# Building the row lists of a mixture-of-experts layer in quarters, and reordering the work around them

### Which function is being tuned?

```python
v = jnp.clip(x @ v_w + v_b, -V_MAX, V_MAX)
a = (-2.0 + v).astype(jnp.complex64) - 1j
G = bk_green_diag(a)                       # two recurrences along the sequence
feats = jnp.stack([G.real, G.imag], axis=-1)
logits = x @ gate_w + gate_b
probs = jax.nn.softmax(logits, axis=-1)
topv, topi = jax.lax.top_k(probs, K)       # K = 2 of 8 experts
topv = topv / jnp.sum(topv, axis=-1, keepdims=True)
comb = jnp.sum(topv[..., None] * jax.nn.one_hot(topi, E, dtype=x.dtype), axis=2)
h = jax.nn.gelu(jnp.einsum('bnd,edf->bnef', x, w1) + b1)
y = jnp.einsum('bnef,efd->bned', h, w2) + b2
ffn_out = jnp.einsum('bne,bned->bnd', comb, y)
feats_c = jnp.clip(feats, -FEAT_CLAMP, FEAT_CLAMP)
spec_out = feats_c @ out_w + out_b
return ffn_out + bk_scale * spec_out
```

### What was edited?

`where`, both halves of `carry` and `pick` are built for one quarter of the choices after another, so that the products of a quarter wait for that quarter alone. The selections for the recurrence (`vtok`, `vsel`) and their products move from ahead of the choices to behind the list operands, and two constants are prepared earlier. The row numbers to fetch are computed in one instruction from the bank and released to the gather; the row numbers to write follow under a semaphore of their own. The constant products go from 24 ahead of the list products to 14 ahead of them and 4 behind the recurrence's products.

```diff
 GpSimd, tile loop:
+                if t == 0:
+                    pool.wait_ge(s["targets_ready"], 1)
                 pool.wait_ge(s["y2_ready"], 2 + t + 1)
 TensorE, behind the rank products:
+            keep_clock(bank[3], 14)
+            per = 2 * SLOTS // CUTS
+            for n in range(2 * SLOTS):
+                if n % per == 0:
+                    pe.wait_ge(s["pick_ready"], n // per + 1)
+                last = nc.tensor.matmul(bank[6][:, 0:2 * TILES], pick[:, n, :], carry[:, n].rearrange("p c t -> p (c t)"),
+                                        start=n == 0, stop=n == 2 * SLOTS - 1)
+            last.then_inc(s["lists_psum"], 1)
+
             pe.wait_ge(s["v_ready"], 1)
...
             last.then_inc(s["v_psum"], 1)
-
-            keep_clock(bank[3], 24)
-            per = 2 * SLOTS // CUTS
-            pe.wait_ge(s["carry_ready"], 1)
-            for n in range(2 * SLOTS):
-                if n % per == 0:
-                    pe.wait_ge(s["pick_ready"], n // per + 1)
-                last = nc.tensor.matmul(...)
-            last.then_inc(s["lists_psum"], 1)
+            keep_clock(bank[3], 4)
 VectorE, list operands:
-            ch.done(V.tensor_tensor(where[:, :, :], lohi_f[:, 1, :]..., C("steps")..., ALU.is_equal))
-            ch.sync()
-            V.tensor_tensor(carry[:, :, 0, :], where[:, :, :], C("code")..., ALU.mult)
-            V.tensor_tensor(carry[:, :, 1, :], where[:, :, :], wk..., ALU.mult).then_inc(s["carry_ready"], 1)
-            per = 2 * SLOTS // CUTS
-            for n in range(CUTS):
-                V.tensor_tensor(pick[:, per * n:per * (n + 1), :], ..., ALU.is_equal).then_inc(s["pick_ready"], 1)
+            per = 2 * SLOTS // CUTS
+            weight = wk[:, :, :].rearrange("p k s -> p (k s)")
+            for n in range(CUTS):
+                at = slice(per * n, per * (n + 1))
+                V.tensor_tensor(where[:, at, :], lohi_f[:, 1, at]..., C("steps")..., ALU.is_equal).then_inc(s["where_ready"], 1)
+                dve.wait_ge(s["where_ready"], n + 1)
+                V.tensor_tensor(carry[:, at, 0, :], where[:, at, :], C("code")[:, at]..., ALU.mult)
+                V.tensor_tensor(carry[:, at, 1, :], where[:, at, :], weight[:, at]..., ALU.mult)
+                V.tensor_tensor(pick[:, at, :], lohi_f[:, 0, at]..., C("iota128")..., ALU.is_equal).then_inc(s["pick_ready"], 1)
 VectorE, when the lists are there:
             dve.wait_ge(s["lists_psum"], 1)
+            V.tensor_scalar(from_row[:, :], bank[6][:, 0:TILES], -1.0, 0.0, ALU.add, ALU.max).then_inc(s["lists_ready"], 1)
             ch.done(V.tensor_copy(lists[:, 0:2, :], bank[6][:, 0:2 * TILES].rearrange("p (c t) -> p c t", c=2)))
             ch.sync()
             ch.done(V.scalar_tensor_tensor(lists[:, 2, :], lists[:, 0, :], 0.0, C("away"), ALU.is_equal, ALU.mult))
-            ch.done(V.tensor_scalar(lists[:, 3, :], lists[:, 0, :], -1.0, 0.0, ALU.add, ALU.max))
-            ch.sync()
-            ch.done(V.scalar_tensor_tensor(to_row[:, :], lists[:, 0, :], -1.0, lists[:, 2, :], ALU.add, ALU.add))
-            V.tensor_copy(from_row[:, :], lists[:, 3, :]).then_inc(s["lists_ready"], 1)
+            ch.sync()
+            V.scalar_tensor_tensor(to_row[:, :], lists[:, 0, :], -1.0, lists[:, 2, :], ALU.add, ALU.add).then_inc(s["targets_ready"], 1)
```

More of the change, by code:

```diff
@@ L1058, in _ @@
             last.then_inc(s["v_psum"], 1)
-            keep_clock(bank[3], 24)
-            per = 2 * SLOTS // CUTS
-            pe.wait_ge(s["carry_ready"], 1)
-            for n in range(2 * SLOTS):
-                if n % per == 0:
-                    pe.wait_ge(s["pick_ready"], n // per + 1)
-                last = nc.tensor.matmul(bank[6][:, 0:2 * TILES], pick[:, n, :], carry[:, n].rearrange("p c t -> p (c t)"),
-                                        start=n == 0, stop=n == 2 * SLOTS - 1)
-            last.then_inc(s["lists_psum"], 1)
+            keep_clock(bank[3], 4)
             pe.sem_inc(s["l1_psum"], 2)
@@ L1440, in _ @@
             ch.done(V.memset(vsel[:, :, :], 0.0))
+            ch.done(V.tensor_copy(beforeb[:, :], C("before")))
+            ch.done(V.memset(onesb[:, :], 1.0))
             ch.sync()
@@ L1448, in _ @@
             best(3 * (PAIRS - 2), SLOTS)
-            ch.done(V.tensor_scalar(vtok[:, :], lg[:, :, NE], -3.0, 3.0, ALU.max, ALU.min))
-            ch.sync()
[L1451 to L1458, removed]
             V.tensor_tensor(wk[:, 0, :], m8[:, :, 1], m8[:, :, 0], ALU.subtract).then_inc(s["gap_ready"], 1)
@@ L1461, in _ @@
                 ch.done(V.tensor_copy(ixf[:, k, :], ix[:, :, k]))
-            V.tensor_copy(beforeb[:, :], C("before"))
-            ch.done(V.memset(onesb[:, :], 1.0))
             ch.sync()
@@ L1515, in _ @@
                 dve.wait_ge(s[f"x2_stored{w}"], 8 * PAIRS)
-            ch.done(V.tensor_tensor(where[:, :, :], lohi_f[:, 1, :].unsqueeze(2).to_broadcast([128, 2 * SLOTS, TILES]),
-                                    C("steps").unsqueeze(1).to_broadcast([128, 2 * SLOTS, TILES]), ALU.is_equal))
-            ch.sync()
[L1519 to L1522, removed]
             per = 2 * SLOTS // CUTS
+            weight = wk[:, :, :].rearrange("p k s -> p (k s)")
             for n in range(CUTS):
-                V.tensor_tensor(pick[:, per * n:per * (n + 1), :], lohi_f[:, 0, per * n:per * (n + 1)].unsqueeze(2).to_broadcast([128, per, 128]),
+                at = slice(per * n, per * (n + 1))
+                V.tensor_tensor(where[:, at, :], lohi_f[:, 1, at].unsqueeze(2).to_broadcast([128, per, TILES]),
+                                C("steps").unsqueeze(1).to_broadcast([128, per, TILES]), ALU.is_equal).then_inc(s["where_ready"], 1)
+                dve.wait_ge(s["where_ready"], n + 1)
+                V.tensor_tensor(carry[:, at, 0, :], where[:, at, :], C("code")[:, at].unsqueeze(2).to_broadcast([128, per, TILES]), ALU.mult)
+                V.tensor_tensor(carry[:, at, 1, :], where[:, at, :], weight[:, at].unsqueeze(2).to_broadcast([128, per, TILES]), ALU.mult)
+                V.tensor_tensor(pick[:, at, :], lohi_f[:, 0, at].unsqueeze(2).to_broadcast([128, per, 128]),
                                 C("iota128").unsqueeze(1).to_broadcast([128, per, 128]), ALU.is_equal).then_inc(s["pick_ready"], 1)
@@ L1533, in _ @@
             V.tensor_scalar(eid[:, :], eidf[:, :], NE - 1.0, None, ALU.min).then_inc(s["eid_ready"], 1)
+            ch.done(V.tensor_scalar(vtok[:, :], lg[:, :, NE], -3.0, 3.0, ALU.max, ALU.min))
+            ch.sync()
+            vt = vtok[:, :].rearrange("p (i k) -> p i k", k=3)
+            for half in range(2):
+                at = B * half
+                V.tensor_copy(vsel[:, 2 * half, at:at + B].rearrange("p (i b) -> p i b", b=2), vt[:, :, 0:2])
+                for b in range(2):
+                    last = V.tensor_copy(vsel[64 * b:64 * b + 64, 2 * half + 1, at:at + B].rearrange("p (i b) -> p i b", b=2)[:, :, b],
+                                         vt[64 * b:64 * b + 64, :, 2])
+            last.then_inc(s["v_ready"], 1)
             dve.wait_ge(s["lists_psum"], 1)
+            V.tensor_scalar(from_row[:, :], bank[6][:, 0:TILES], -1.0, 0.0, ALU.add, ALU.max).then_inc(s["lists_ready"], 1)
             ch.done(V.tensor_copy(lists[:, 0:2, :], bank[6][:, 0:2 * TILES].rearrange("p (c t) -> p c t", c=2)))
```

### What does the profiler show before the change?

One profiled execution on the slowest core, in us unless ns is written; L12 is line 12 of the kernel. 1 busy time (PEld: TensorE's weight loads), 2 busy tenths in 40 slices (PEclk: granted clock), 3 DMA queues, 4 the chain that ended last, 5 costly groups with the idle time before them and its releaser, 6 DMA issues.

```text
span 610.3 us, 12307 instructions
## 1 busy us (share of the span) xinstructions
PE 534.5 (88%) x4076; PEld 438.5 (72%) x4077; DVE 365.0 (60%) x1090; ACT 295.0 (48%) x718; POOL 171.1 (28%) x133
## 2 busy tenths in 40 slices
PE   0999996898988889999997969999999999999940
PEld 0987993454545667777664659999999999999940
DVE  3397796675746787777567933545575345445423
ACT  0002313556666455555431025766767766766710
POOL 0003850111201000000000031655555655555530
PEclk9997997999999999999998988999999999999985
DMA  8755000000000000000297011233224232233229
GB/s 228 274 233 181 1 1 0 1 1 1 1 2 1 1 2 22 20 21 22 71 403 278 0 27 21 39 45 46 39 41 52 41 45 45 39 44 47 34 26 287
DMA packets 28131, 40.95 MB, mean 67 GB/s; under 512 B 5990, under 2 KB 25740, under 8 KB 27528
## 3 DMA queue, kind: packets, MB, share of 16 engines
q1 hardware_dynamic: 15484, 28.15, 13.0%
q0 software_dynamic: 9216, 9.44, 10.6%
q10 hardware_dynamic: 3390, 2.85, 1.6%
HBM read 28.55 MB, written 11.87 MB: 66 GB/s over the span
## 4 chain that ended last, share of the span: by engine, by line
PE 67%; DVE 15%; DMA 5%; issue 4%; ACT 4%; ACTq 1%; POOL 1%; SPq 0%; DVEq 0%; POOLq 0%
PE bank L1111 15%; PE scores_ps L1085 5%; PE bank L1085 5%; PE bank L735 5%; PE scores_ps L1089 3%; PE bank L1089 3%; PE bank L821 3%; PE bank L760 2%; PE scores_ps L899 2%; DMA planes<-place_a,place_c 2%; DVE arena L1311 2%; PE bank L959 2%; PE bank L1066 2%; DVE rows L1168 2%; PE scores_ps L735 2%
## 5 line engine op out<-in xcount | busy, mean ns | idle before, releaser
L1111 PE MATMUL bank<-arena,vx 128*128 x576 | 106.2, 334 | 0.0
L434 POOL DMA_INDIRECT planes<-place_a,place_c x48 | 77.9, 1622 | 92.7 <-ACT place_a L714 80.0
L1111 PEld LDWEIGHTS bank<-arena,vx 128*128 128x128 f32 x576 | 92.3, 190 | 5.7
L684 ACT ACTIVATE arena<-arena 128x1158 f32 x48 | 56.0, 1169 | 62.6 <-ACT vx L696 36.6
L421 POOL DMA_INDIRECT rows<-x_rows,place_c x48 | 47.6, 992 | 100.2 <-DVE place_c L1542 85.9
L1715 DVE TENSOR_TENSOR place_a<-bank,place_a 128x192 f32<-128x192 f32 x48 | 17.2, 358 | 78.8 <-PE bank L1111 64.5
L696 ACT ACTIVATE vx<-scores_ps,arena 128x128 f32<-128x128 f32 x144 | 39.8, 376 | 24.0 <-PE scores_ps L1089 23.8
L696 ACT ACTIVATE vx<-bank,arena 128x128 f32<-128x128 f32 x144 | 39.8, 375 | 14.2 <-PE bank L1089 14.2
L735 PE MATMUL bank<-cst,ones 128*128 128x384 f32 x116 | 41.8, 500 | 0.0
L1311 DVE TENSOR_TENSOR arena<-scores_ps,cst 128x876 f32<-128x876 f32 x32 | 34.1, 1067 | 6.7 <-PE scores_ps L902 6.3
L1085 PE MATMUL scores_ps<-vx,arena 128*128 128x128 f32 x288 | 37.3, 281 | 0.0
(11 more groups left out here) (299 smaller groups left out, 1140.1 us busy)
## 6 DMA issues: line engine op xcount, KB each, us to landing
arena<-in_w_dram SPq DMA_DIRECT2D x1, 4632.0 KB, 22.0
arena<-in_w_dram SPq DMA_DIRECT2D x1, 4608.0 KB, 15.0
arena<-in_xwin_dram SPq DMA_DIRECT2D x1, 3888.0 KB
arena<-in_wpatch_dram SPq DMA_DIRECT2D x5, 729.0 KB
planes<-zero SPq DMA_DIRECT2D x1, 2688.0 KB, 9.9
x_rows<-rows SPq DMA_DIRECT2D x8, 288.0 KB, 3.3
arena<-planes SPq DMA_DIRECT2D x4, 576.0 KB, 6.3
cst<-in_consts_dram SPq DMA_DIRECT2D x1, 1045.5 KB, 6.2
```

Source lines behind the costliest of these rows:

```text
L434: pool.indirect_dma_start(out=planes, out_offset=bass.IndirectOffsetOnAxis(ap=to_row[:, t:t + 1].bitcast(U32), axis=0), in_=y2[:, t % 4, : ...
L684: A.activation(w1s[:, w, :], w1[:, ds(e * W1C, W1C)], ACT.Copy).then_inc(s["w1_copied"], 1)
L1111: last = nc.tensor.matmul(bank[5 + w][:, 0:D], hT[:, w, 128 * c:128 * (c + 1)], w2[:, c, ds(e0 * D, D)], start=c == 0, stop=c == FC - 1)
```

### What were the times without the change?

| | |
|---|---|
| median of 3 runs | 612.64 us (610.85 to 613.18) |
| the profiled execution | 612.09 us, span 610.3 us |
| TensorE busy over the span | 534.5 us (88%) |
| mean granted TensorE clock, share of full | 0.962 |
| last copy of logits on VectorE (L1380) begins | 324.02 us |
| rank products (L1042) begin | 328.79 us |
| VectorE reads the finished lists (L1536) from | 358.08 us |
| first gather (L421) begins, first transpose of its rows (L1077) begins | 359.93 us, 362.86 us |
| granted clock 350 to 360, 360 to 370, 370 to 380 us | 1.00, 0.66, 1.00 |

### What was predicted before the run?

The prediction took a serial chain of VectorE operands, TensorE list products, gather and TensorE-bound expert tiles to set the time. A first transpose 5.3 us earlier plus about 2 us from the clock gave -7.3 us: 605.3 us, range 602.3 to 609.0.

### What happened to the run time?

Run time went down by 0.91%.

With the change the kernel takes 606.25 us (605.65 to 608.12) against 612.9 us in the same job; the ratio is 0.9909, 95% interval 0.9887 to 0.993. In a second job the same changed kernel took 604.98 us (603.83 to 606.22) against 612.47 us, ratio 0.9887 (0.9864 to 0.9911). So it is faster by about 1%: the medians differ by 6.7 and 7.5 us. The ratios are estimated over all the runs of a job, so they differ a little from the quotient of the medians (0.9891 in the first job).

A forecast was written before the change was run, and what follows sets the result against it.

The forecast's parts named there:

- the lists come earlier: List products on TensorE, waiting on VectorE's operands: lists ready at 353.5 us instead of 358.08 us, 4.6 us earlier.
- a quarter costs 3.84 us: VectorE building list operands: 0.79 + 0.68 + 0.68 us for mask and carry and 1.69 us for pick, per quarter.
- the fourth quarter's products take 2.7 us: TensorE's last list products, begun at 350.8 us: a quarter of 10.86 us, ending the lists at 353.5 us.
- the sum: Forecast times added along the chain: operands from 335.4 us, lists at 353.5 us, first transpose 5.3 us earlier.
- the operands start 1.4 us earlier: VectorE ahead of the choices: without selections and two constants there, operands start at 335.4 us instead of 336.79 us.
- row numbers straight from the bank save about 0.7 us: Between the lists and the gather: taking row numbers straight from the bank saves about 0.7 us more.
- the first transpose comes 5.3 us earlier: Start of the expert tiles on TensorE, behind the gather landing at about 357.5 us: 5.3 us earlier.
- TensorE's clock stays up and gives back about 2 us: First expert tile: without 4.8 us idle ahead, slow first products (2.56 us against 1.34 us) and neighbouring groups regain about 2 us.
- the 1.3 us forecast: Recurrence's products on TensorE behind the lists: 1.3 us, filling it with eight constant records to about 357.5 us.
- the clock could fall during the list products: List products: idle 1.1 us per quarter halves the clock, quarters take 5.4 us, kernel about 615 us; chance of slower 0.03.

### Why was the prediction right, and which steps of it were off?

The kernel went from 612.9 us to 606.25 us (ratio 0.9909, 0.9887 to 0.993); 605.3 us had been forecast. **The main cause is that the row lists are ready 4.69 us earlier in a serial chain: TensorE multiplies one quarter of the operands while VectorE builds the next, with its queue free for them (2.99 us), and VectorE starts on the operands sooner (1.70 us).** From the last copy of logits to the reading of the lists 29.37 us pass in the changed kernel against 34.06 us before. Another 0.74 us come from a shorter way from the lists to the gather, and 0.97 or 2.55 us, by the profile, from the first tile, where TensorE's clock differs. From the first product of the second layer to the end the span has 238.20 us before and 238.85 and 238.30 us in two profiles of the changed kernel.

- *That the lists come earlier because products start on a quarter of the operands, behind fewer products of constants (`keep_clock`).* Right, and it takes both the quarters and a TensorE that is free for them. The stretch from first operand to lists shrank from 21.29 to 18.30 us. With the quarters alone in the kernel before, 48 constant records still held TensorE until 349.67 us while the first quarter had been ready since 341.6 us, and the kernel took 611.97 us against 611.98. With mask and carry built whole in the changed kernel and 23 constant products ahead, so that TensorE is fed until the first pick is there, the stretch took 20.34 us. So 2.04 us of the 2.99 us come from the quarters, and 0.95 us from TensorE being free in time: the recurrence's products (1.48 us) left its queue ahead of the lists, the constants became fewer, and they ran at full clock.
- *That a quarter costs 3.84 us.* It cost 3.80 us. Instructions of 576 and 2304 elements took 0.76 and 2.56 us, so the fixed part is about 0.16 us. The Trainium skill, "VectorE: DVE Perf Modes", in the section on the TRN2 errata, gives an fp32 tensor_tensor of N elements (N + 151)/0.96 ns, which is 0.757 and 2.557 us; the trace agrees.
- *That the fourth quarter's products take 2.7 us, a quarter of the run of 96 records.* They took 2.92 us. A run of 96 records took 10.86 us and one of 24 took 2.92 us; both fit a fixed part of about 0.27 us for each run (an estimate from these two numbers), which the last quarter now pays whole and of which the forecast had a fourth. Hence 18.30 us where the sum had 18.1 us.
- *That the operands start 1.4 us earlier without the selections and two constants ahead.* They started 1.70 us earlier. The selections alone account for 1.09 us (with them put back, the stretch from the last logits to the first operand was 12.16 us instead of 11.07), the two constants for about 0.3 us; the other 0.3 us is a wait of VectorE for the rank products (0.28 us before), which ran at 0.34 us instead of 0.50 and no longer held it up.
- *That row numbers straight from the bank save about 0.7 us.* 0.74 us: from reading the lists to the first gather 1.11 us instead of 1.85.
- *That the first transpose comes 5.3 us earlier.* Counted from the last logits it came 5.22 us earlier (33.62 us against 38.84). That the sum is so close is partly luck: the start of the operands brought 0.3 us more than forecast, the last quarter's products cost 0.2 us more, and from the gather to the transpose 3.14 us passed instead of 2.93, which the sum had as unchanged.
- *That TensorE's clock stays up and gives back about 2 us.* This step failed as a certainty. In the first profile of the changed kernel the clock still fell to 0.50 (1.2 GHz) at 361 us, and the first twelve matmul records of the first tile took 2.56 us of the chain, as before; the stretch from first transpose to the second layer gained only 0.97 us. In a second profile of the same kernel the clock stayed at 1.00, the twelve took 1.34 us, and the stretch gained 2.55 us. The stretch of 9.24 us before is itself one profile: the kernel before with quarters, whose tiles are the same, took 8.46 us. So "about 2 us" lies between what the two profiles show, and no run gives a mean. What had been left out is idle time: the constants covered the wait for the gather but for 0.7 us, since the recurrence's products took 0.82 us instead of the 1.3 us forecast, and another 1.16 us followed, in which TensorE waited for VectorE to take the first transpose. The Trainium skill, "TensorE: Matmul & The Clock Gate", Part 1, says that the number of matmuls at half clock at the start of one and the same kernel varies from run to run. These two profiles show such a difference in the middle of a kernel: in one the first twelve records of the tile and part of the next twelve (1.21 us against 0.87) were at half clock, in the other none.
- *That the clock could fall during the list products, with a gap in every quarter, and make the kernel slower.* The fall came, and its cost did not. In four of the five profiles with quartered operands and 14 constant products ahead (the changed kernel's second, the one without constants behind the recurrence's products, the one with more of them, the one with the selections ahead) the granted clock was 0.50 during the list products: for about 3.4 us in three of them, for about 6.8 us with the selections ahead. It came behind 2.08 to 2.10 us in which TensorE waited for the first quarter, as the constants had run out. Only the changed kernel's first profile stayed at 1.00; there the constants had run partly at half clock and lasted until 0.40 us before the first quarter. All five took 18.29 or 18.30 us from first operand to lists. At half clock 25 records ran in 5 us, so that a quarter of 24 takes about 4.8 us (an estimate from that count; 5.4 us had been reckoned) against VectorE's 3.80 us: TensorE fell behind, and caught up at full clock before the last quarter. With the selections ahead it caught up only as the last quarter's operands came. The forecast of a slower kernel had the fall last through all four quarters. No profile shows such a fall, which does not rule it out, and with the selections ahead no room was left for a longer one.

What stays open is the worth of the changed kernel's own four constant products ahead of the first tile, which leave 0.7 us of the first gap and all of the second open. Without them the kernel took 608.14 us, with the change 606.25 and 604.98 us in two jobs, and the intervals overlap. With one more ahead and two between the transposes, so that both gaps are filled, it took 603.64 us; in one job all four of its executions (603.48 to 605.13 us) were shorter than all nine without constants (606.14 to 612.12 us), so filling both gaps pays against filling none.

### What carries over to other kernels?

When a producer and a consumer on two engines form a serial chain, cutting the operands into pieces helps only if the consumer's queue is free when the first piece arrives: here filler products pinned the start, and the cut alone brought nothing. Move what nobody needs yet behind the last operand, where the engine waits anyway; it is then worth its own length and no more. Filler products that are meant to keep the clock up should be tried over every gap until the dense work begins, the short ones between dependent steps too. Here a few short gaps were enough for a fall in some executions, and fourteen products ahead of the lists ran out 2.1 us too early in four of five profiles. A single profile doesn't tell whether the clock stays up: read the granted clock of the stretch in every profile there is, also where the time of the stretch shows nothing.

### What did the runs show of the hardware that had not been expected?

TensorE's gaps of 0.63 to 0.72 us and 1.16 us ahead of the first expert tile, with two short transposes between, were followed by the half clock in two of four profiles (the changed kernel's first, and the one with the selections put back ahead of the choices: 8.27 and 8.28 us from the first transpose to the first product of the second layer) and by the full clock in the other two (the changed kernel's second, and the one with mask and carry built whole: 6.69 us both). After idle times of 3.42, 4.75 and 4.82 us ahead of the first transpose (without the constants behind, the kernel before with quarters, the kernel before) the half clock came each time. In the two pairs the gap ahead of the first transpose was 0.69 and 0.72 us where the clock fell and 0.65 and 0.63 us where it stayed; four profiles do not tell whether that matters. After 3.14 us of idle time ahead of the rank products, with the selections ahead, those products and the 28 constant records behind them ran at full clock (9.19 us), whereas in the change's first profile, after only 2.04 us, the clock was 0.50 from about 330.3 to 333.7 us and the same 28 records took 10.88 us. After 3.42 us there, in the kernel before and in the one with the quarters alone, the clock was at 0.50 as the rank products ran. Ahead of the list products idle times of 2.08 to 2.10 us were followed by the half clock in four of four profiles, and 1.69 us, with mask and carry built whole, was not. So the length of one gap doesn't decide it. In the first tile the fall costs the changed kernel 1.6 us. During the list products it cost nothing in four profiles, since it ended before the last quarter. Behind the rank products it costs nothing in the changed kernel, since the constants end before the first operands are ready, while with 24 constants ahead, as in the kernel before, it delays the lists (48 records took 16.33 and 17.83 us in two profiles, and 46 at full clock 15.00 us).
